# A fused transformer block in fp32 on one core: start-up order, DMA transposes in pairs, and k's elu split between two engines

**Profile.** How to read it: one execution, slowest core, us unless ns; L and a number is a source line. 1 busy time by engine, 2 the same in 40 slices (tenths; PEclk the granted TensorE clock), 3 DMA queues, 4 the chain that set the end, 5 groups by cost and what they waited for, 6 DMA issues and landing times.

```text
span 317.9 us, 4757 instructions
## 1 busy us (share of the span) xinstructions
PE 283.2 (89%) x1474; PEld 202.2 (64%) x1488; DVE 260.4 (82%) x402; ACT 242.4 (76%) x389; POOL 193.3 (61%) x184
## 2 busy tenths in 40 slices
PE   0999979999998998999999999999998989689843
PEld 0967666677576657765786568666776467348432
DVE  2268869579989989997999799987899899887871
ACT  1434456587799999999899988977899978646993
POOL 1003467753685478486967676749457967684573
PEclk9999999999999999999999999999999999999999
DMA  7962000030000212148005500420124121331212
GB/s 243 328 162 69 0 1 0 2 133 19 17 1 17 44 24 52 26 106 199 0 27 130 130 0 9 93 41 0 27 51 100 27 42 33 99 66 43 76 35 83
DMA packets 44552, 20.30 MB, mean 64 GB/s; under 512 B 32176, under 2 KB 44272, under 8 KB 44528
## 3 DMA queue, kind: packets, MB, share of 16 engines
q1 hardware_dynamic: 43920, 19.42, 24.2%
q10 hardware_dynamic: 608, 0.59, 0.6%
HBM read 8.98 MB, written 4.19 MB: 41 GB/s over the span
## 4 chain that ended last, share of the span: by engine, by line
PE 37%; DVE 7%; issue 5%; ACT 5%; POOL 3%; DMA 3%; SPq 1%; POOLq 0%; DVEq 0%; ACTq 0%
PE ps_front L450 27%; PE ps_gu L450 5%; PE ps_dn L450 2%; ACT shared L976 2%; DMA shared<-yw 1%; PE ps_front L705 1%; DVE shared L1758 1%; DVE hmax L1877 1%; DMA shared<-hw 1%; DVE shared L1871 1%; POOL den L1425 1%; ACT hw L1117 1%; POOL x1T_lo L1436 1%; DVE shared L1898 1%; POOL shared L1454 1%
## 5 line engine op out<-in xcount | busy, mean ns | idle before, releaser
L1441 POOL TENSOR_TENSOR shared<-shared 128x704 f32<-128x704 f32 x32 | 54.0, 1706 | 8.5 <-ACT shared L1094 8.5
L1871 DVE TENSOR_TENSOR shared<-sw_b,ps_gu 128x1408 f32<-128x1408 f32 x30 | 48.4, 1614 | 9.0 <-PE ps_gu L450 8.9
L450 PE MATMUL ps_front<-xT_hi,Wc_hi 128*128 128x512 f32 x96 | 43.8, 456 | 1.1 <-DVE kphi L1788 1.1
L450 PE MATMUL ps_gu<-W1T,shared 128*128 128x512 bf16 (+1 forms) x166 | 37.8, 360 | 5.5 <-DMA shared<-yw 3.1
L450 PE MATMUL ps_front<-xT_lo,Wc_hi 128*128 128x512 f32 x96 | 38.1, 397 | 0.0
L450 PE MATMUL ps_front<-xT_hi,Wc_lo 128*128 128x512 f32 x96 | 38.0, 396 | 0.0
L1432 POOL TENSOR_TENSOR attn<-rcp,num 128x512 f32<-128x512 f32 x16 | 21.4, 1338 | 26.2 <-DVE rcp L1821 26.2
L1094 ACT ACTIVATE shared<-shared,ymax 128x704 f32<-128x704 f32 x32 | 27.6, 879 | 8.6 <-DVE shared L1871 8.3
L1425 POOL TENSOR_TENSOR num<-qphi,kvsum 128x512 f32<-128x512 f32 x16 | 23.6, 1476 | 16.3 <-DVE kvsum L1810 14.2
L450 PEld LDWEIGHTS ps_gu<-W1T,shared 128*128 128x128 bf16 x180 | 16.0, 97 | 26.4 <-issue 7.0
L1454 POOL TENSOR_TENSOR shared<-shared 128x256 f32<-128x256 f32 x32 | 25.5, 805 | 11.1 <-DVE shared L1898 11.1
(11 more groups left out here) (198 smaller groups left out, 759.8 us busy)
## 6 DMA issues: line engine op xcount, KB each, us to landing
out_dram<-shared SPq DMA_DIRECT2D x32, 128.0 KB, 1.9
x_in<-in_x_dram SPq DMA_DIRECT2D x7, 512.0 KB, 4.5
shared<-in_L_ffn_w_gate_up_dram SPq DMA_DIRECT2D x1, 1408.0 KB, 8.7
shared<-in_L_attn_W_qkv_dram SPq DMA_DIRECT2D x3, 256.0 KB, 5.0
shared<-in_L_ffn_w_down_dram SPq DMA_DIRECT2D x1, 704.0 KB, 10.0
x_in<-in_x_dram ACTq DMA_DIRECT2D x1, 512.0 KB, 6.6
shared<-yw SPq DMA_TRANSPOSE x32, 2.3
shared<-hw SPq DMA_TRANSPOSE x24, 2.8
```

The costliest lines, as they stand in the source:

```text
L450: return nc.tensor.matmul(o, lhsT, rhs, start=start, stop=stop)
L1441: nc.gpsimd.tensor_tensor(gu[:, j, F:F2], gu[:, j, F:F2], gu[:, j, 0:F], ALU.mult).then_inc(s_hid, 1)
L1871: V.tensor_tensor(gu[:, j, :], sw_b[:], gu_bank(m, j)[:, 0:F2], ALU.mult).then_inc(s_gu, 1)
```

**Old kernel.**

- time, median of 3 runs: 322.7 us (322.09 to 322.82)
- the profiled execution: its time / its span: 319.7 us / 317.9 us
- PE busy: 283.2 us (89%)
- VectorE (DVE) busy: 260.4 us (82%)
- ScalarE (ACT) busy: 242.4 us (76%)
- GpSimd (POOL) busy: 193.3 us (61%)
- DMA transposes of `yw`: 32, 2.3 us each from issue to landing (median)
- load of x's first chunk, on ACT's queue: 512 KB, 6.6 us from issue to landing

**Task.**

```python
# x: (128, 32, 256) fp32, 4096 rows of 256
x = x + attn(cond(x))          # cond: x W_base^T + scaled LoRA (4 experts) through Wt, A, B, Wp
x = x + ffn(cond2(x))          # cond2: x W^T + scaled LoRA (8 experts)

# attn, linear and causal, elementwise in each of the 256 features
q, k, v = split(y @ W_qkv.T);  q, k = elu(q) + 1, elu(k) + 1
out = q * cumsum(k * v) / (q * cumsum(k) + 1e-9)      # cumsum over the 32 positions
return out @ W_out.T * 0.25

# ffn: rows of y, of the hidden and of the weights rounded to 8-bit levels of their own maximum
gate, up = split(quant(y) @ quant(w_gate_up).T)       # 256 -> 2 x 704
return quant(silu(gate) * up) @ quant(w_down).T       # 704 -> 256
```

**Patch.** Five things, and new orders of the lists on all engines:

1. `bp_product` makes each result for both halves in one matmul of 128 columns, where it made two of 64 columns.
2. x's first chunk is loaded by SyncE's queue, third in its list, where ACT's queue loaded it. PE now does qkvT1's transposes and the ZW product ahead of the first transposes of x.
3. `warm_up`: seven matmuls of 512 columns on zeros (a row of memset) stand ahead of all other PE work.
4. The DMA transposes of `yw` take two tiles at once: 16 in place of 32; `yqT` is laid out by tile.
5. k's elu: DVE took two operations, `(e - 1) + 1` on SBUF and a maximum with the product in PSUM. Now DVE takes one, `max(e - 1, k)`, which gives the PSUM bank back (`s_kelu`), and ACT adds 1 (`phi_k`).

```diff
+            sp.dma_start(x_in[0][:], x_v[0]).then_inc(x_loaded[0], 16)     # after wqkv_in[2:4] and wt_in
-            act.dma_start(x_in[0][:], x_v[0]).then_inc(x_loaded[0], 16)
...
-            def y_transpose(m, b, t):
-                sp.wait_ge(s_yw, 2 * m + t // 2 + 1)
-                wait(sp, gu_ps, TT * (m - 2) + t + 1)
-                sp.dma_start_transpose(yqT[b][:, :, t * P:(t + 1) * P], yw[:, t, :]).then_inc(yT_in[t], 16)
+            def y_transpose(m, b, g):
+                sp.wait_ge(s_yw, 2 * m + g + 1)
+                wait(sp, gu_ps, TT * (m - 2) + 2 * g + 2)
+                sp.dma_start_transpose(yqT[b][:, 2 * KD * g:2 * KD * (g + 1), :],
+                                       yw[:, 2 * g:2 * g + 2, :].rearrange("p t d -> p (t d)")).then_inc(yT_in[g], 16)
...
-                for i in range(2 * KD):
+                for m in range(KD):
                     for k in range(KD):
-                        last = mm(prep_bank("BP")[:, i * ER1:(i + 1) * ER1], wpT[:, k, (i // 2) * P:(i // 2 + 1) * P],
-                                  b1_in[:, :, k * R:(k + 1) * R], k == 0, k == KD - 1)
+                        last = mm(prep_bank("BP")[:, m * 2 * ER1:(m + 1) * 2 * ER1], wpT[:, k, m * P:(m + 1) * P],
+                                  b1_in[:, :, k * R:(k + 1) * R].unsqueeze(1).to_broadcast([P, 2, E1, R]),
+                                  k == 0, k == KD - 1)
...
-                         "k0": (s_kphi, 2, 1), "q0": (s_qelu, 2, 1), "v0": (s_kv, 2, 1),
+                         "k0": (s_kelu, 2, 1), "q0": (s_qelu, 2, 1), "v0": (s_kv, 2, 1),
...
+            def warm_up():
+
+                pe.wait_ge(s_dconst, 1)
+                for _ in range(7):
+                    mm(ps_dn[:], hw[0][:, 0:P], hw[0][:, 0:512], True, True)
...
                 a1_transposes()
-                x_transposes(0, 0, 0)
                 qkv_transposes(1)
                 zw_product()
+                x_transposes(0, 0, 0)
                 x_transposes(0, 0, 1)
...
+            def phi_k(n, k):                                               # on ACT
+                act.wait_ge(s_kelu, 2 * n + k + 1)
+                nc.scalar.activation(kphi[:, k, :], kphi[:, k, :], ACT.Identity, bias=one[:]).then_inc(s_kphi, 1)
...
+            V.memset(hw[0][:], 0.0).then_inc(s_dconst, 1)
...
-            def elu_k(n, k):
+            def elu_k(n, b, k):
                 o = kphi[:, k, :]
                 dve.wait_ge(s_exp, 4 * n + 2 * k + 1)
-
-                V.tensor_scalar(o, o, 1.0, 1.0, ALU.subtract, ALU.add).then_inc(s_elu, 1)
-
-            def phi_k(n, b, k):
-                o = kphi[:, k, :]
-                dve.wait_ge(s_elu, 2 * n + k + 1)
-                V.scalar_tensor_tensor(o, head_bank(b, f"k{k}")[:], 1.0, o, ALU.add, ALU.max).then_inc(s_kphi, 1)
+                V.scalar_tensor_tensor(o, o, 1.0, head_bank(b, f"k{k}")[:], ALU.subtract, ALU.max).then_inc(s_kelu, 1)
```

The new orders, by the example of PE's `step`:

```diff
+                gate_up(c[2], p[2], 0)
+                down(c[3], 0)
                 x_transposes(c[0], p[0], 0)
+                x_transposes(c[0], p[0], 1)
+                down(c[3], 1)
                 x1k_job(c[2], p[2], 0)
-                x_transposes(c[0], p[0], 1)
-                down(c[3], 0)
-                gate_up(c[2], p[2], 0)
+                gate_up(c[2], p[2], 1)
+                z_job(c[0], p[0])
                 x1k_job(c[2], p[2], 1)
-                down(c[3], 1)
-                z_job(c[0], p[0])
-                gate_up(c[2], p[2], 1)
+                gate_up(c[2], p[2], 2)
                 qkv_job(c[0], p[0], "k0")
                 qkv_job(c[0], p[0], "q0")
-                gate_up(c[2], p[2], 2)
                 out_job(c[1], 0)
...
                 y_job(c[1], p[1], 0)
+                qkv_job(c[0], p[0], "q1")
+                qkv_job(c[0], p[0], "v1")
+                y_job(c[1], p[1], 1)
                 down(c[3], 3)
-                qkv_job(c[0], p[0], "q1")
-                y_job(c[1], p[1], 1)
-                qkv_job(c[0], p[0], "v1")
```

More of the change, by code:

```diff
@@ L150, in adaln_attn_ffn_kernel @@
         unmagic = sb("unmagic", [P, 1])
+        one = sb("one", [P, 1])
         magic = sb("magic", [P, 1])
@@ L193, in adaln_attn_ffn_kernel @@
         x1k = [tile([P, TT, D]) for _ in range(2)]
-        yqT = [tile([P, KD, CH], BF16) for _ in range(2)]
+        yqT = [tile([P, TT * KD, P], BF16) for _ in range(2)]
         gu = tile([P, TT, F2])
@@ L231, in adaln_attn_ffn_kernel @@
         s_ystat, s_yq, s_yw, s_x1k = sem("s_ystat"), sem("s_yq"), sem("s_yw"), sem("s_x1k")
-        yT_in, hT_in = [sem(f"yT_in{t}") for t in range(TT)], [sem(f"hT_in{i}") for i in range(2)]
+        yT_in, hT_in = [sem(f"yT_in{g}") for g in range(2)], [sem(f"hT_in{i}") for i in range(2)]
         s_hw = sem("s_hw")
@@ L361, in start_up @@
                 hid_transpose(0, 3)
+                store(0, 1)
+                y_transpose(2, 0, 0)
                 hid_transpose(1, 0)
-                y_transpose(2, 0, 0)
                 hid_transpose(1, 1)
+                load_x(6, 0)
+                y_transpose(2, 0, 1)
                 store(0, 0)
-                y_transpose(2, 0, 2)
-                y_transpose(2, 0, 1)
+                hid_transpose(1, 2)
+                store(1, 0)
+                store(1, 1)
                 store(0, 2)
-                load_x(5, 1)
+                hid_transpose(1, 3)
                 store(0, 3)
[L371 to L376, removed]
                 y_transpose(3, 1, 0)
@@ L379, in start_up @@
                 hid_transpose(2, 1)
+                y_transpose(3, 1, 1)
+                store(2, 0)
+                store(1, 2)
+                hid_transpose(2, 2)
                 store(1, 3)
[L381 to L387, removed]
                 hid_transpose(2, 3)
-                store(2, 0)
                 y_transpose(4, 0, 0)
-                y_transpose(4, 0, 1)
                 hid_transpose(3, 0)
                 hid_transpose(3, 1)
-                store(2, 3)
[L395 to L401, removed]
-                hid_transpose(4, 0)
[L403 to L409, removed]
+                load_x(7, 1)
+                store(2, 2)
+                y_transpose(4, 0, 1)
+                hid_transpose(3, 2)
+                hid_transpose(3, 3)
+                store(2, 1)
+                y_transpose(5, 1, 0)
+                store(2, 3)
+                store(3, 0)
+                store(3, 3)
+                hid_transpose(4, 1)
+                store(3, 1)
+                y_transpose(5, 1, 1)
+                store(3, 2)
+                hid_transpose(4, 0)
+                hid_transpose(4, 2)
                 hid_transpose(4, 3)
-                hid_transpose(4, 2)
-                store(3, 2)
+                y_transpose(6, 0, 0)
                 hid_transpose(5, 0)
-                y_transpose(6, 0, 0)
                 hid_transpose(5, 1)
-                store(4, 1)
                 y_transpose(6, 0, 1)
-                y_transpose(6, 0, 2)
                 store(4, 0)
                 store(4, 2)
-                y_transpose(6, 0, 3)
+                store(4, 1)
                 store(4, 3)
@@ L802, in start_up @@
                 spread_scales("sw2", 8, OT)
+                spread_scales("sd", OT, OT + KD)
+                xa_job(0, 0)
                 z_job(2, 0)
+                y_job(0, 0, 0)
+                qkv_job(2, 0, "k0")
+                qkv_job(2, 0, "q0")
                 y_job(0, 0, 1)
-                spread_scales("sd", OT, OT + KD)
-                qkv_job(2, 0, "k0")
+                qkv_job(2, 0, "v0")
                 gate_up(0, 0, 0)
-                qkv_job(2, 0, "q0")
                 x1k_job(0, 0, 0)
+                qkv_job(2, 0, "k1")
@@ L820, in start_up @@
+                x_transposes(3, 1, 1)
                 y_job(1, 1, 0)
-                qkv_job(2, 0, "v1")
-                x_transposes(3, 1, 0)
+                z_job(3, 1)
                 y_job(1, 1, 1)
-                x_transposes(3, 1, 1)
+                qkv_job(3, 1, "k0")
                 gate_up(1, 1, 0)
-                z_job(3, 1)
+                qkv_job(3, 1, "q0")
+                gate_up(1, 1, 1)
+                x1k_job(1, 1, 0)
                 down(0, 0)
-                x1k_job(1, 1, 0)
@@ L962, in finish @@
                 down(NCH - 1, 3)
+            warm_up()
             start_up()
@@ L1151, in start_up @@
                 exp_of(1, 1, "k0")
+                w2_high()
                 exp_of(1, 1, "q0")
                 first_inverse(0, 1)
-                w2_high()
+                phi_k(1, 0)
+                w1_copy(0)
                 exp_of(1, 1, "k1")
                 exp_of(1, 1, "q1")
-                w1_copy(0)
+                phi_k(1, 1)
                 w1_copy(1)
+                w1_copy(2)
+                wd_copy(0)
                 x1_high(0, 0)
@@ L1162, in start_up @@
                 x_high(2, 0, 1)
-                w1_copy(2)
-                wd_copy(0)
                 wd_copy(1)
```

(176 more changed lines are left out.)

566 lines of the change are left out of this document (259 added, 307 removed).

**After the run.** New time over old: 0.974, so faster.

The changed kernel takes 314.06 us (median of 4 runs, 313.74 to 314.70), the kernel before 322.6 us beside it (322.09 to 322.82): a ratio of 0.974 (95% interval 0.9719 to 0.9761). The gain of 8.5 us is nearly three times the 3 us forecast.

The account below looks back on a forecast made before the run. TensorE was taken to bound the kernel from x's first chunk until about 260 us. Start-up 2.5 us, elu's move near zero and 0.5 us for bank, orders and paired transposes gave 322.7 - 3 = 319.7 us, range 316.2 to 322.9.

Parts of the forecast that it names:

- the sum for the start-up: From x's landing to the first z product on TensorE: the start-up changes together were counted at 2.5 us.
- work lifted ahead of x: TensorE's start: W_qkv transposes and the ZW product, needing no x, go first, taking about 2.5 us out of the path.
- TensorE's pace: Start-up: if the products of zeros bring TensorE to its later pace sooner, three transpose groups give another 1 us.
- some tenths: Start-up: the halved product of B was put at some tenths of a us.
- the mark-down: Start-up, against the gain: ScalarE and VectorE copies and later loads must keep up; x may land later on SyncE's queue.
- The early pace: TensorE's start: four fp32 transposes take 1.09 us there and 0.63 us at 14.79 us.
- the use of the zeros: TensorE's start: products of zeros may bring the later pace sooner, three transpose groups then giving another 1 us.
- "Near zero" for the steady part: Steady part: k's elu moves work from VectorE to ScalarE, then about 57 of 60 us, below TensorE: near zero gain.
- The way named to a loss: Steady part: ScalarE becomes pacer, k sums and out's product wait, ending near 326 us; slower overall had chance 0.14.
- The 0.5 us for the bank, the tail and the orders: Steady part and 260 to 290 us: k's bank returned earlier and new orders recover TensorE idle time; paired transposes counted too.
- The base: The starting time from which the forecast gain was subtracted: 322.7 us.

**Why the prediction was too small.**

The main cause of the gain is the one that was named: TensorE's way from x's landing to the first z product, on a path that TensorE bounds for most of the span. In the first pair of traces it fell from 10.63 us (8.06 to 18.69) to 6.23 us (7.97 to 14.20). With the start-up alone on the old kernel the time went from 322.26 to 316.52 us, ratio 0.981 (0.976 to 0.986); with the start-up taken out of the changed kernel it was 4.2 us longer than the changed kernel, 318.28 us. So the start-up carries some 4 to 6 of the 8.5 us. The rest of the change (new orders, k's elu and paired transposes together) took the old kernel from 322.26 to those 318.28 us, ratio 0.989 (0.986 to 0.992); which of the three does it was not shown.

- **The step that failed is the sum for the start-up: 2.5 us forecast, 3.7 to 4.5 us measured at the first z product.** The mechanism was right and the size was off. The forecast had 2.5 us for work lifted ahead of x, 1 us for TensorE's pace and "some tenths" for B's product, and marked them down by more than 1 us, since copies and loads might not keep up and x might land later. Measured: W_qkv's transposes and the ZW product stood between 8.94 and 11.50 us before, so 2.56 us were lifted. The remaining transposes on that path run 1.0 us faster than in the first trace of before, but only 0.35 us faster than in the second, where the faster pace came sooner and z stood at 17.86 us. B's product gave 0.89 us. Nothing of the mark-down came: between x and z TensorE had no idle time in either kernel, and x's load took 5.7 to 6.1 us from issue to landing in the four traces with it on SyncE's queue, 6.5 to 8.1 us in the four on ACT's.
- **B's product (the one that now makes both halves in one matmul) was put at some tenths and gave 0.89 us.** Sixteen fp32 matmuls with 64 moving columns took 1.7 us: 3.43 us for the group of 24, less 1.73 us that the eight of 256 columns take in the same trace by themselves (13.06 to 14.79). That is 0.11 us each. Eight with 128 columns take 0.8 us, 0.10 each. The same columns in half the matmuls took half the time. The Trainium skill, "TensorE: Matmul & The Clock Gate", section "LDWEIGHTS (loading the stationary operand)", puts a load's time at the stationary operand's columns over 1.2; for 128 columns that is 107 ns as an estimate, and the spacing in the trace fits it (0.11 us per matmul of 64 columns). The trace's own rows show a load as 0.19 us long and overlapping the next one, so that the loads set this spacing is argued, not shown.
- **The early pace was read rightly, the use of the zeros less so.** Four transposes of x went from 1.09 to about 0.5 us. Without the products of zeros the groups ahead of x are slow again, but hide in the wait for x; x's eight transposes take 1.83 us in place of 1.06, the way from x to z is 0.6 us longer, and the kernel takes 313.43 us, not more than the 314.06 us with them, which come from another comparison. Four transposes at a granted 0.50 take 1.05 us further on in the second trace of the kernel before, so the first 1.09 us fit the pace of 1.2 GHz, though the column shows 1.00 there. The Trainium skill, same page, section "Part 1: The HAM clock gate", says that the throttled state is the default and that activity releases it; the lengths at the start agree (1.09, then 0.63 us at 14.79).
- **"Near zero" for the steady part was right.** A chunk takes 33.03 us, before 33.12, and ScalarE is busy 56.12 of 60 us where about 57 were forecast. ScalarE's added operation takes 709 ns, not the 632 that were assumed. The Trainium skill, "ScalarE: Activation LUTs", section "What ACT_TABLE_LOAD costs", gives about 280 ns + 0.833 ns per element for a bias from memory, 707 ns as an estimate for 512; the trace agrees.
- **The way named to a loss, with ScalarE as the pacer, is real in part and did not come about in the changed kernel.** With k's elu split in the old lists the kernel takes 332.18 us, 3.3% more: ScalarE's added 1 stands ahead of what TensorE waits for, and a chunk takes 33.77 us. But TensorE stays the busier of the two there (32.50 against 31.47 us of that chunk), and of the 12.1 us between that trace and the first one of before most stand in the first chunks and behind the last chunk's z product; how much of them the added 1 causes was not shown. In the changed kernel ScalarE's list has another order; that this order alone keeps the loss out was not tried.
- **The 0.5 us for the bank, the tail and the orders was too small as well.** In the first pair of traces it measured 1.5 us: 0.5 by the second chunk, where the wait of 0.45 us for k's bank is gone, and most of the rest between chunk 4 and the last product with G. The tail gave nothing (47.22 us from that product to the last down product before, 47.26 after). In the times, the change without its start-up gave 4.0 us.
- **The base was not the trace's.** The gain was worked out from an execution of 319.7 us and taken off a median of 322.7. The 3 us between the two were in the table and were not asked about. In a second trace of before (321.77 us) the granted clock falls to 0.50 twice: near 43 us behind a wait of 1.77 us, in a stretch that takes 1.96 us more than in the first trace, and near 275 us, with 1.3 us more. The trace of the changed kernel has no fall before 300 us. So part of the 2.5 us that the first pair of traces does not show is likely such falls, of which the changed kernel has fewer. How much is not settled: at mean granted clocks of 0.998, three runs of before took 317.83, 319.47 and 320.76 us, so its time also moves without them, and x's load on ACT's queue, 6.5 to 8.1 us long, is a rival that was not followed up. Why the clock falls is not settled either: with the wait of 1.78 us put back, the changed kernel kept its clock in the traced execution and took 314.37 us.

**What to carry to other kernels.**

On a path that one engine bounds from a first load to the end, price the start-up by its rows, term by term, and mark nothing down that no row shows to wait. Count small fp32 matmuls by their number as well as by their columns. When the profiled execution and the median differ by as much as the gain that is asked about, take a second trace before working from the first: here two traces of one kernel put the same start-up path at 10.63 and 9.91 us.

**What the runs showed of the hardware that was not expected.**

- The same program with the same wait (1.77 us) kept its clock in one execution and fell to 0.50 for some 3.5 us in another; with the same wait the old kernel with the new start-up kept it, and so did the changed kernel with a wait of 1.78 us put back at that place (one trace each).
- The column of the granted clock shows 1.00 for the first microseconds, in which four fp32 transposes take 1.09 us; at a granted 0.50 they take 1.05 us, and 0.60 us at 1.00 later.
- Eight fp32 matmuls of 128 moving columns took 0.8 us, and sixteen of 64 columns 1.7 us: at 64 columns a matmul with weights of its own was no cheaper than at 128 (0.11 and 0.10 us).
- x's first load, 512 KB, took 6.5 to 8.1 us from issue to landing on ACT's queue in four traces, and 5.7 to 6.1 us third on SyncE's queue in four.
- The time of the kernel before varied from 318.60 to 326.13 us over 13 runs in one comparison, and its median was 319.61 us in another; the changed kernel stayed within 313.74 to 314.70 us in its four runs.
